# First steps of pair 0 by graph, second working copies, and maxima in blocks of four heads, with all orders planned anew

### Which function is being tuned?

```python
# 64 graphs of 128 nodes, 384 features
h = jnp.maximum(_layernorm(x), 0.0)
x = x + L0(h, adj)     # twice: u = h h^T; softmax, * adj; h Wl, h Ws, h Wr; ctx; norm, relu
h = jnp.maximum(_layernorm(x), 0.0)
x = x + L1(h, adj)     # q, k, v; 12 heads of 32; masked softmax; probs @ v
h = jnp.maximum(_layernorm(x), 0.0)
x = x + L2(h, adj)     # twice: u = h (h Wleft)^T and h (h Wright)^T by triangle; exp; ctx; norm, relu
h = jnp.maximum(_layernorm(x), 0.0)
x = x + L3(h, adj)     # q, k, v; 12 heads; adj as bias; softmax; probs @ v; Wo
```

### Which lines change?

Steps may now be of one graph: `ldx/0.0.0` is the load of graph 0 of pair 0, and so on for the statistics, the norm (`xv`, `xp`, `xs`, `ln`), the transposes (`T`), the split (`Th`, `Tl`), the product `u` and the projection `hl`. Only pair 0 in stage 0 uses this. `hT_hi` and `hT_lo` become one tile laid out by graph; the factor of 256 of the split moves into the norm's reciprocal, so that `Tl` is a plain subtraction. The right projection of stages 0 and 1 gets its working copy in the place of the values, the keys of stage 2 in that of the attention weights; `hrb` no longer waits for `hll`, nor `kb` for `qw`. The ones and zeros beside the values are therefore written later (`on`). In stage 5 the maxima and negations of pairs 2 and 3 come in blocks of 4 heads (`ma10`, `sn10`, ...). The order of every engine's steps and the PSUM banks are new throughout; the load of columns and beta (`ldb`) goes from the second place in the load queue to the last of its first loads. Steps `xh`, `xl` and `tt` are written in the code but stand in no order.

```diff
-        "ldx.0.1 ldb.0.0 ldx.0.0 ldx.0.3 ldw.0.0 ldw.1.0 ldw.2.0 ldr.0.0 lda.0.0 lda.0.1 ldx.0.2 lda.0.2 ldw.3.0 ldw.4.0 "
-        "ldw.5.0 ldt.0.2 ldt.0.1 lda.0.3 ldt.0.0 ldt.0.3 ldr.1.0 tr02.2.0 tr01.2.0 tr11.2.0 tr10.2.0 tr12.2.0 tr00.2.0 "
...
+        "ldx/0.0.0 ldx.0.1 ldx/1.0.0 ldw.0.0 ldw.1.0 ldw.2.0 ldr.0.0 lda.0.1 ldx.0.3 lda.0.0 ldx.0.2 ldw.3.0 ldw.4.0 "
+        "ldt.0.0 ldt.0.3 lda.0.3 ldw.5.0 lda.0.2 ldt.0.1 ldr.1.0 ldt.0.2 ldb.0.0 tr01.2.0 tr02.2.0 tr12.2.0 tr11.2.0 "
+        "tr10.2.0 tr00.2.0 tr02.2.1 tr00.2.1 tr01.2.1 tr11.2.1 tr12.2.1 tr10.2.1 tr02.2.2 tr01.2.2 tr00.2.2 tr10.2.2 "
+        "tr12.2.2 tr11.2.2 tr01.2.3 tr00.2.3 tr02.2.3 tr11.2.3 tr10.2.3 tr12.2.3 tr00.5.0 tr01.5.0 tr02.5.0 tr11.5.0 "
...
-        "T.0.1@01 T.0.0@23 u.0.1@0 u.0.0@2 hl.0.1@34 hl.0.0@56 hr.0.0@34 A.0.0@2 hr.0.1@56 hs.0.0@34 T.0.2@01 A.0.1@7 "
...
+        "T/0.0.0@01 T.0.1@23 T/1.0.0@01 u/0.0.0@4 u.0.1@2 u/1.0.0@4 hl.0.1@01 hl/0.0.0@56 hl/1.0.0@56 hr.0.0@01 A.0.0@4 "
+        "hr.0.1@56 hs.0.0@01 T.0.2@23 A.0.1@7 hs.0.1@01 cx.0.0@34 u.0.2@2 hl.0.2@67 cx.0.1@34 hr.0.2@56 T.1.0@12 "
...
-        "ln.0.1 ln.0.0 Th.0.1 Th.0.0 wh.0.0 wh.1.0 un.0.0 wh.2.0 un.0.1 rs.0.0 ue.0.0 hlh.0.1 hlh.0.0 ue.0.1 wh.3.0 "
...
+        "ln/0.0.0 Th/0.0.0 ln.0.1 wh.0.0 ln/1.0.0 Th.0.1 Th/1.0.0 wh.2.0 wh.1.0 un.0.0 un.0.1 rs.0.0 ue.0.1 hlh.0.1 "
+        "ue.0.0 hlh.0.0 wh.3.0 Ah.0.0 hrh.0.0 wh.4.0 ln.0.2 Th.0.2 hrh.0.1 wh.5.0 Ah.0.1 ln.0.3 ldw.8.0 rs.1.0 un.0.2 "
...
-        "x0.0.1 xa.0.1 x0.0.0 xa.0.0 x0.0.3 Tl.0.1 xa.0.3 be.0.0 Tl.0.0 wl.0.0 um.0.1 um.0.0 wl.1.0 wl.2.0 sb1.2.0 "
...
+        "x0/0.0.0 xa/0.0.0 x0.0.1 xa.0.1 x0/1.0.0 Tl/0.0.0 xa/1.0.0 wl.0.0 Tl.0.1 Tl/1.0.0 um.0.1 um.0.0 wl.2.0 wl.1.0 "
+        "hlb.0.1 sm1.0.1 sb1.2.1 x0.0.3 sm2.0.1 sm1.0.0 xa.0.3 sm3.0.1 sm2.0.0 hlb.0.0 sm3.0.0 sm4.0.0 x0.0.2 sm4.0.1 "
...
+        "ab00.5.1 x0.5.3 pn1.5.0 xa.5.3 ql.5.2 pn0.5.0 vb.5.2 ma10.5.2 Ol1.5.0 ma12.5.2 ma11.5.2 ab10.5.2 ab11.5.2 Tl.5.3 "
+        "ab12.5.2 ma01.5.2 ma00.5.2 ma02.5.2 pr1.5.1 ab02.5.2 pf1.5.1 s5.5.3 pn1.5.1 ab00.5.2 wf1.5.0 Ol0.5.0 ab01.5.2 "
+        "kl.5.3 ql.5.3 pr0.5.1 pf0.5.1 pn0.5.1 ma11.5.3 ab11.5.3 Ol1.5.1 ma10.5.3 ma12.5.3 ab10.5.3 Ol0.5.1 ab12.5.3 "
+        "vb.5.3 ma00.5.3 ma01.5.3 ab00.5.3 ab01.5.3 ma02.5.3 ab02.5.3 pr1.5.2 pf1.5.2 pr0.5.2 wf1.5.1 pn1.5.2 pf0.5.2 "
...
-        "xv.0.1 xp.0.1 xs.0.1 xv.0.0 xp.0.0 xs.0.0 hll.0.0 xv.0.3 xv.0.2 xp.0.3 xs.0.3 xp.0.2 xs.0.2 hrl.0.0 hll.0.1 "
...
+        "xv/0.0.0 xp/0.0.0 xs/0.0.0 xv.0.1 xp.0.1 xs.0.1 xv/1.0.0 xp/1.0.0 xs/1.0.0 hll.0.1 xv.0.3 xp.0.3 xs.0.3 hll.0.0 "
...
+def block(base, j, c, s, p):
+
+    return nth[(f"{base}{j}{c}" if (f"{base}{j}{c}", s, p) in nth else f"{base}{j}", s, p)]
...
-        hT_hi = sb("hT_hi", [P, PAIRS, C, J, P], F16)
-        hT_lo = sb("hT_lo", [P, PAIRS, C, J, P], F16)
+        hT = sb("hT", [P, PAIRS, 2, J, C, P], F16)
...
-        val_hi = sb("val_hi", [P, PAIRS, J, H, HD + 1], F16)
-        val_lo = sb("val_lo", [P, PAIRS, J, H, HD + 1], F16)
+        val = sb("val", [P, PAIRS, 2 * J * H * (HD + 1)], F16)
...
-        aT = sb("aT", [P, PAIRS, 2, J, P], F16)
-        aT_m = sb("aT_m", [P, PAIRS, 2, 2, J, P], F16)
+        aT_all = sb("aT_all", [P, PAIRS, 3, 2, J, P], F16)
...
+        def second_work(p, of_graph):
+
+
+            if of_graph:
+                t = val[:, p, 0:2 * J * D]
+            else:
+                t = aT_all[:, p, :, :, :, :].rearrange("q k l j i -> q (k l j i)")
+            return t.bitcast(F32).rearrange("q (j d) -> q j d", j=J)
+
...
+        def values(p, k):
+            return val[:, p, :].rearrange("q (k j h e) -> q k j h e", k=2, j=J, h=H)[:, k, :, :, :]
+
+        def place_of(kind, s, p):
+
+            if kind in ("hrb", "hrh", "hrl"):
+                return second_work(p, True)
+            if s == 2 and kind in ("kb", "kh", "kw"):
+                return second_work(p, False)
+            return work[:, p, :, :]
+
...
-                    gp.wait_ge(done[of_part], nth[of_part, s, p])
-                    last = nc.gpsimd.tensor_scalar(sigma[:, p, 1, :], mv[:, p, :, 1], eps, 1.0, ALU.add, ALU.mult)
+                    gp.wait_ge(done[of_part], nth[of_part, s, p, g_last])
+                    last = nc.gpsimd.tensor_scalar(sigma[:, p, 1, cut], mv[:, p, cut, 1], eps,
+                                                   UNIT if kind == "xv" else 1.0, ALU.add, ALU.mult)
...
-            nc.vector.memset(val_hi[:, :, :, :, HD:HD + 1], SH).then_inc(fills_ready, 1)
-            nc.vector.memset(val_lo[:, :, :, :, HD:HD + 1], 0.0).then_inc(fills_ready, 1)
...
+                elif kind == "on":
+
+                    v.wait_ge(done["hrl"], nth["hrl", 1, p])
+                    nc.vector.memset(values(p, 0)[:, :, :, HD:HD + 1], SH)
+                    last = nc.vector.memset(values(p, 1)[:, :, :, HD:HD + 1], 0.0)
+                    last.then_inc(done["on"], 1)
...
-                    last = lo_part(flat3(hT_lo[:, p, :, :, :]), of("T", s, p)[:, 0:J * D], flat3(hT_hi[:, p, :, :, :]),
-                                   SH if s in NORMED else 1.0)
+                    v.wait_ge(done["Th"], nth["Th", s, p, graphs[-1]])
+                    cut = slice(graphs[0], graphs[-1] + 1)
+                    last = nc.vector.tensor_tensor(rows_of(hT, p, 1, cut), by_graph("T", s, p)[:, cut, :],
...
-                    if kind == "hrb":
+                    if kind == "hsb":
                         v.wait_ge(done["hll"], nth["hll", s, p])
-                    elif kind == "hsb":
-                        v.wait_ge(done["hrl"], nth["hrl", s, p])
-                    last = nc.vector.scalar_tensor_tensor(out=work[:, p, :, :], in0=by_graph(job, s, p), scalar=PROJ,
+                    last = nc.vector.scalar_tensor_tensor(out=place_of(kind, s, p), in0=by_graph(job, s, p), scalar=PROJ,
...
-                    if k:
-                        v.wait_ge(done["qw"], nth["qw", s, p])
+                    wait_row_read(v, s, p)
...
-                        for c in range(C):
+                        for c in (int(digits[1]),) if len(digits) == 2 else range(C):
...
-                        for c in range(C):
+                        for c in (int(digits[1]),) if len(digits) == 2 else range(C):
...
+                    cut = slice(R * int(digits[1]), R * int(digits[1]) + R) if len(digits) == 2 else slice(0, H)
+                    act.wait_ge(done["ma"], block("ma", j, int(digits[1]), s, p) if len(digits) == 2 else nth[f"ma{j}", s, p])
+                    last = nc.scalar.activation(max_h[:, p, j, 1, cut], max_h[:, p, j, 0, cut], ACT.Copy,
+                                                bias=math.log(SE), scale=-1.0)
...
-                    dst, cut = of(job, s, p)[:, o * J * P:(o + 1) * J * P], slice(o * P, (o + 1) * P)
+                    dst = of(job, s, p)[:, o * J * P:(o + 1) * J * P].rearrange("p (j i) -> p j i", j=J)
+                    cut = slice(o * P, (o + 1) * P)
                     for c in range(C):
                         last = parts(dst, (w_hi[:, n, c, cut], w_lo[:, n, c, cut]),
-                                     (flat2(hT_hi[:, p, c, :, :]), flat2(hT_lo[:, p, c, :, :])), c == 0, c == C - 1)
+                                     (hT[:, p, 0, :, c, :], hT[:, p, 1, :, c, :]), c == 0, c == C - 1)
...
-                    for c in range(C):
-                        for g in range(J):
-                            at_col = (c * J + g) * P
-                            last = transpose(dst[:, at_col:at_col + P], work[:, p, g, c * P:(c + 1) * P])
+                    pe.wait_ge(done[source[0]], nth[(*source, graphs[-1])])
+                    for g in graphs:
+                        for c in range(C):
+                            last = transpose(by_graph("T", s, p)[:, g, c * P:(c + 1) * P], work[:, p, g, c * P:(c + 1) * P])
```

More of the change, by code:

```diff
@@ L183, in parse @@
         kind, s, p = step.split(".")
-        out.append((kind, int(s), int(p), tuple(int(b) for b in banks)))
+        kind, _, part = kind.partition("/")
+        out.append((kind, int(s), int(p), (int(part),) if part else tuple(range(J)), tuple(int(b) for b in banks)))
     return out
@@ L203, in number_signals @@
     for steps in STEPS.values():
-        for kind, s, p, _ in steps:
+        for kind, s, p, graphs, _ in steps:
             signal = signal_of(kind)
             number[kind, s, p] = count[signal] = count.get(signal, 0) + 1
+            for g in graphs:
+                number[kind, s, p, g] = count[signal]
+            if signal in BY_BLOCK and len(kind) == 4:
+                number[kind[:3], s, p] = count[signal]
     return number, count
+def block(base, j, c, s, p):
+    return nth[(f"{base}{j}{c}" if (f"{base}{j}{c}", s, p) in nth else f"{base}{j}", s, p)]
 nth, TOTAL = number_signals()
@@ L232, in banks_before @@
     last, before = {}, {}
-    for kind, s, p, banks in STEPS["tensor"]:
+    for kind, s, p, graphs, banks in STEPS["tensor"]:
+        if (kind, s, p) in before:
+            continue
```

(141 more changed lines are left out.)

39 lines of the change are left out of this document (18 added, 21 removed), and 170 rows, old and new, of the table SCHEDULE.

### Where does the old version spend its time?

How to read it: one execution, slowest core, us unless ns; L and a number is a source line. 1 busy time by engine, 2 the same in 40 slices (tenths; PEclk the granted TensorE clock), 3 DMA queues, 4 the chain that set the end, 5 groups by cost and what they waited for, 6 DMA issues and landing times.

```text
span 370.5 us, 9026 instructions; the slowest of 8 cores (365.6 to 370.5 us)
## 1 busy us (share of the span) xinstructions
PE 331.3 (89%) x3440; PEld 246.6 (67%) x3440; DVE 292.1 (79%) x938; ACT 247.0 (67%) x529; POOL 247.2 (67%) x277
## 2 busy tenths in 40 slices
PE   0598999999999798789899999999999997898595
PEld 0465667666677475658788887788787775766363
DVE  1687999977998579758868656847877999999964
ACT  2565775455365687869998653674546698999951
POOL 3119855598998977988859633334488669875770
PEclk9999999999999889989999999999999999999989
DMA  6986522022031024855859620010000034276983
GB/s 180 272 218 175 186 65 64 1 65 65 23 86 44 3 58 58 152 112 89 96 107 172 129 65 2 8 36 2 0 2 0 4 58 73 60 135 80 169 177 113
DMA packets 57499, 31.53 MB, mean 85 GB/s; under 512 B 51696, under 2 KB 54000, under 8 KB 57456
## 3 DMA queue, kind: packets, MB, share of 16 engines
q1 hardware_dynamic: 55008, 21.91, 30.6%
q10 hardware_dynamic: 2448, 9.05, 8.7%
HBM read 16.79 MB, written 1.57 MB: 50 GB/s over the span
## 4 chain that ended last, share of the span: by engine, by line
PE 56%; DVE 13%; POOL 10%; ACT 8%; DMA 7%; issue 3%; SPq 2%; DVEq 0%; ACTq 0%
PE psum L966 18%; PE psum L968 17%; PE psum L967 17%; DMA eT<-e 5%; PE psum L994 4%; POOL e L548 3%; DVE w_lo L571 3%; ACT scores L934 2%; DMA x_cur<-x 2%; DVE hT_lo L571 2%; POOL rstd L486 2%; DVE stats L590 2%; POOL shift L493 2%; SPq L433 1%; POOL p_lo L542 1%
## 5 line engine op out<-in xcount | busy, mean ns | idle before, releaser
L966 PE MATMUL psum<-w_hi,hT_hi 128*128 128x384 f16 x264 | 86.7, 328 | 0.7 <-DVE w_lo L571 0.3
L967 PE MATMUL psum<-w_lo,hT_hi 128*128 128x384 f16 x264 | 86.7, 328 | 0.0
L968 PE MATMUL psum<-w_hi,hT_lo 128*128 128x384 f16 x264 | 86.5, 328 | 0.0
L966 PE MATMUL psum<-hT_hi,w_hi 128*128 128x256 f16 x288 | 80.3, 279 | 3.3 <-DVE hT_lo L571 2.7
L967 PE MATMUL psum<-hT_lo,w_hi 128*128 128x256 f16 x288 | 80.0, 278 | 0.0
L968 PE MATMUL psum<-hT_hi,w_lo 128*128 128x256 f16 x288 | 80.0, 278 | 0.0
L548 POOL TENSOR_TENSOR e<-scores,e 128x512 f16<-128x512 f32 x48 | 56.7, 1189 | 19.9 <-ACT e L823 19.4
L542 POOL TENSOR_TENSOR p_lo<-work,p_hi 128x768 f16<-128x768 f32 x24 | 39.7, 1655 | 39.4 <-ACT p_hi L823 39.1
L934 ACT ACTIVATE scores<-scores,max_h 128x128 f32<-128x128 f32 x192 | 60.0, 389 | 1.2 <-DVE abs_h L775 0.9
L620 DVE SCALAR_TENSOR_TENSOR work<-psum,row 128x768 f32<-128x768 f32 x36 | 34.1, 952 | 9.5 <-PE psum L968 6.4
L994 PE MATMUL psum<-ident,work 128*128 128x128 f32 x168 | 26.0, 292 | 17.0 <-ACT work L832 15.6
(11 more groups left out here) (120 smaller groups left out, 855.7 us busy)
## 6 DMA issues: line engine op xcount, KB each, us to landing
stage_w<-weights ACTq DMA_DIRECT2D x13, 576.0 KB, 3.8
stage_w<-weights SPq DMA_DIRECT2D x6, 576.0 KB, 7.7
x_cur<-x SPq DMA_DIRECT2D x4, 384.0 KB, 7.5
out<-work SPq DMA_DIRECT2D x8, 192.0 KB, 2.1
row<-rows SPq DMA_DIRECT2D x1, 960.0 KB, 8.7
eT<-e SPq DMA_TRANSPOSE x48, 3.4
row<-rows SPq DMA_DIRECT2D x1, 576.0 KB, 12.0
row<-rows ACTq DMA_DIRECT2D x1, 576.0 KB, 5.1
```

Of the source, the lines that this page charges most:

```text
L966: nc.tensor.matmul(dst, lhs[0], rhs[0], start=first, stop=False)
L967: nc.tensor.matmul(dst, lhs[0], rhs[1], start=False, stop=False)
L968: return nc.tensor.matmul(dst, lhs[1], rhs[0], start=False, stop=last)
```

### How fast was the old version?

| What | us |
|---|---|
| median of 3 runs | 372.68 (372.31 to 372.93) |
| profiled execution, device time | 372.27 |
| its span on the slowest core | 370.5 |
| TensorE busy | 331.3 |
| VectorE busy | 292.1 |
| ScalarE busy | 247.0 |
| GpSimd busy | 247.2 |

### What happened to the run time?

Run time stayed within half a per cent, up by 0.37%.

| | before | after |
|---|---|---|
| median of 21 runs each | 372.38 us | 373.71 us |
| ratio of after to before | | 1.0037, 95% interval 1.0023 to 1.0051 |
| profiled execution, device time | 372.27 us | 374.15 us |
| its span on the slowest core | 370.5 us | 372.4 us |

The change made the kernel 1.3 us slower, although its first steps do come earlier. Runs in which a whole die ran slower are left out of every ratio and of every mean over runs here.

The account below looks back on a forecast made before the run. TensorE, busy 331.3 of 370.5 us, was taken as the bound, so its 39.2 us of idle time had to shrink. Sum: 372.7 - 3.0 - 1.5 - 0.7 = 367.5 us, range 363.5 to 371.5.

Parts of the forecast that it names:

- 3 us at the start: Up to the first projection: loading and normalizing half of pair 0 first, with an earlier weight split, gains 3 us.
- 1.5 us in the middle: Stretch from 150 us and waits for turned exponentials: new places and order for keys and right projection gain 1.5 us.
- 0.7 us at the end: Last 25.5 us: maxima by four heads start the first exponential earlier, but ScalarE is already busy 14.58 of 15 us; 0.7 us.
- The head stage: From 150 us: TensorE's 5.6 us idle and 7.3 us waiting for turned exponentials would shrink, within the middle's 1.5 us.
- The way to a slower kernel: Start waits for weights and late-loaded columns, new order opens waits in head stages: 375 us; chance of slower 0.11.

### Why was the prediction wrong?

The prediction was 367.5 us, three gains added up: 3 us at the start, 1.5 us in the middle and 0.7 us at the end. Measured were 373.71 us against 372.38 before.

**The 3 us at the start: right in size where they arise, wrong as a term of the sum.** With pair 0 loaded, normed and turned by graph, TensorE's first projection begins 2.5 us earlier (15.4 instead of 17.9 us, mean of eight cores), and the transposes of pair 2 (T.0.2) 3.2 us earlier. The prediction called TensorE the bound because it was busy 331.3 of 370.5 us, and so counted every microsecond won at the start as won at the end. That is the step that failed. In the changed kernel the lead of 3.2 us is 0.0 us at 120 us. With the new start alone, followed by the old order of everything, the kernel took 373.57 us, a ratio to before of 1.0022 (0.9995 to 1.0049); the lead of 3.1 us was 1.2 us at 55 us, 0.7 us at the second product with the values and 0.5 us at the last matmul. On the slowest core of that run TensorE waited 1.09 us for a low part from GpSimd at 35.68 us and 0.86 us for one from VectorE at 54.84 us. The other engines are nearly as full as TensorE where it seems to be the bound: from 90 to 112 us GpSimd is busy 21.04 of 22 us in the kernel before and VectorE 19.59. A lead of one engine stays only if the others can come along.

**The 1.5 us in the middle: the wrong sign, and the main cause of the slower kernel.** The prediction expected the second working copies and the new order to save waits here. With the old orders the whole changed code took 371.86 us, a ratio of 1.0002 (0.9978 to 1.0026), so the copies show no gain by themselves. What the new orders did is in the stretch from 50 to 106 us. With the orders of this stretch alone (all four engines', and TensorE's banks) taken from the kernel before, and all else new, TensorE was busy 21.75 of 22 us from 90 to 112 us, as before, instead of 19.25, and the kernel took 372.66 us against 373.18 for the one before, a ratio of 0.9989 (0.9961 to 1.0018) where the change has 1.0037 (1.0023 to 1.0051). The mean core took 368.8 us instead of 369.9 (the kernel before 368.7 and 368.9 in two series): these orders make up about all that the change lost. They do not bring the forecast gain back, as the old orders lose most of the start's lead too.

How the new orders lose it is read from the trace; the steps were not tried one by one, nor one engine's order alone. ScalarE reached the rounding of the left projection at 64.37 us, though VectorE had begun to write it at 54.26 us, because it waited 6.08 us for an earlier entry of its order. GpSimd idled 10.83 us, for this rounding and for statistics of another pair that now stand ahead of it; among the same steps it idles 14.3 us instead of 11.6 in all (12.8 with the old orders of this stretch). From 84 to 102 us the chain then lay on GpSimd alone, and TensorE waited 1.36 and 1.10 us ahead of two transposes, where it had waited 0.12 us each before. The Trainium skill, "PSUM — Partial Sum Buffer", section "Engine vs sequencer instructions", says that the queues of ScalarE, VectorE and GpSimd are strictly first in, first out; the wait of 6.08 us with a ready rounding behind it agrees.

**The head stage.** The prediction expected fewer waits there. In the changed kernel the second product with the values waits 3.80 us for the turned exponentials on the slowest core (before 2.15), and it begins 2.0 us later than before on the mean core, while the scores ahead of it are 0.6 us late. At the first context product of stage 3, some 50 us on, 1.5 us of this are left. The long wait stays with the old orders of 50 to 106 us (3.71 us). A kernel that went back to the old orders from 126 us on took 376.44 us, but its join made a wait of 3.2 us of its own, so the price of the new order in the head stage is not shown.

**The 0.7 us at the end: less idle time, but no time won.** TensorE's idle time from 270 us to its last matmul is 9.6 us a core instead of 11.3. Yet the changed kernel is 1.9 us late at 290 us and 1.9 us late at the last matmul. At least in part the longer busy time at a lower clock takes the gain back: TensorE has 7.7 us at half clock behind 270 us instead of 3.9. The prediction held that ScalarE was full there and that maxima in blocks could bring little. In the new order the blocks are what keeps ScalarE full: with whole maxima in the places of the first blocks the kernel took 378.66 us and ScalarE was busy 11.44 of 15 us from 330 to 345 us, instead of all 15.

**The way to a slower kernel** that the prediction named was that weights and the columns loaded last would hold up the start, and new waits in the head stages. The first half is not what happened (the lead held until 90 us), the second is a part of it.

**The clock.** The sum had no term for it. In the changed kernel each core had the half clock (1.2 instead of 2.4 GHz) for 18.0 us of its span instead of 12.9 (means of eight cores), and over all runs the mean granted clock was 0.9775 instead of 0.983. TensorE's 3440 matmuls kept it busy 332.5 us instead of 331.6, so that of the 1.95 us by which the profiled mean core is longer (370.33 instead of 368.38 us) 0.87 us is busy time and 1.08 us idle time. That a lower clock makes the busy time longer shows among the cores of the kernel before: four with 10.2 us at half clock are busy 331.1 us, two with 17.1 and 17.8 us 333.1 us, by estimate 0.3 us for each us at half clock. With the old orders of 50 to 106 us the idle time was 35.7 us, about 1 us less than in the kernel before, but the busy time 332.8 us, at a mean clock of 0.977. So the clock is not what makes the difference that was undone, but what less idle time wins there, longer busy time takes back. Which orders lower it is not shown: the kernel with the old orders from 126 us on had 0.977 as well.

### What carries over to other kernels?

A busy share near 90% does not make an engine the bound that every gain is measured by. Before a gain at the start is counted at the end, look at each later stretch for a second engine that is as full, and for the step where the two meet; the lead of the first is worth there what the second can follow. When the orders of all engines are planned anew, compare for each engine the longest gaps in front of ready work: a step that waits at the head of an in-order queue holds up its followers on the next engine, and the bill can come 40 us later on a third. Less idle time is not yet less time: look at the granted clock of the same stretch too. What a part is worth depends on the order around it: whole maxima, with which the kernel before does well, cost 5 us in the new order, so a part is tried in the order that it will have.
